# Five edits to a kernel of attention, Mamba and two expert mixtures: search bounds, a gate, a step's magnitude, and the order of the start

## Chip, cores and metric

The kernel runs on one core of a Trainium2 chip, with its five engines: TensorE (PE; PEld is its loading of weights), VectorE (DVE), ScalarE (ACT), GpSimd (POOL) and SyncE (SP), which only starts DMA transfers here. The metric is the device time of one execution in microseconds (us), and of several runs the median.

## What is computed

Eight sequences x[b] (512 rows of 128 numbers, float32) pass two layers, each of them modulated by six vectors per sequence that come from `silu(c) @ wmod`; the third and sixth are forced away from zero (`sign * max(|g|, 0.25)`).

Layer 0: layer norm and modulation, then attention with 8 heads of 16. In every row of 512 scores the largest `top_k = 102` are multiplied by 1.24 before pooling, a small convolution and the softmax. Then a mixture of eight experts (top 2, all of them computed for all rows) with `silu`.

Layer 1: layer norm and modulation, then a Mamba block, in which the step is `delta = softplus(dt + dt_b)`, followed by a scan over 16 states. Then a second mixture of eight experts, where each row goes to two experts with a capacity of 153 rows: `o = silu(h * g) @ w_proj + b_proj` with `h = x @ w_fc + b_fc` and `g = x @ w_gate + b_gate`, and the result is multiplied by the sixth vector of the layer.

## The kernel before, in words

**Two chains.** One chain (`att`) does attention of sequence b + 1 while the other (`rest`) does the mixture, Mamba and second mixture of sequence b. Each step of the work is a Python generator per engine, which yields estimates of its time in microseconds and the semaphores that it waits for; `weave` runs through them at build time, always emits the instruction whose start by these estimates is the earliest, and between equal starts the chain that is further behind its share (its total work, 532.0 and 467.5, stands in the call). So every engine has one fixed order of instructions in which both chains are mixed.

**The search.** A sequence has 32 tiles of 128 rows of scores, 4096 rows in all, each held as float16 with unit variance. For every row a threshold t is looked for above which between 94 and 101 scores lie (`WIN_LO`, `WIN_HI`; MIDDLE is 97.5). There are five rounds. In each the scores at or above t are counted, on VectorE (`dve_search`, L763) and for 8 or 14 tiles on ScalarE by Sign (`act_search`, L745). After each of the first four rounds t is moved in the rows that are outside: after the first two by `(count - 97.5) / 143` (L787 to L789), after the third and fourth along the chord between the two bounds of the row, `lo_tc` (the last t with too many above it) and `hi_tc` (the last with too few), each a pair of threshold and count (L793 to L801). `dve_guess` sets the bounds at first to (-30, 512) and (30, 0). In `dve_choice` the exact rank is then taken from the eight largest scores below t (L897, L904).

**The path for rows that are still outside.** `dve_ranks` sums the flags of the last count. If any row is outside, VectorE forms all 32 masks of the sequence again (L874 to L877), and in `dve_choice` each tile that has such a row takes 13 maxima of eight and 12 replacements instead of one maximum (L909 to L914).

**Mamba's step.** `dve_mamba` adds `dt_b` to the two halves of the product in PSUM (L1461) and takes the absolute value of both halves in one instruction (L1465); `act_mamba`, which has copied the rows of B and C before that (`keptB`, L1427), takes exp of minus that (L1432) and ln (L1436), and VectorE puts softplus together from them (L1469 to L1480).

**The second mixture.** In `act_experts1`, `dve_experts1` and `pe_experts1` each of 8 experts has four chunks of up-projection. ScalarE adds the bias (`hid`, L1783), VectorE forms the product h * g (L1824), ScalarE takes tanh of half of it (L1792), VectorE forms `(tanh + 1) * product` (L1831), PE projects down (L1759) and ScalarE scales by half of the sixth vector (`gbh`, L1798).

**The start.** `dve_setup` waits for PE's modulation products and forms the modulations of both layers (L370 to L383). All engines wait for that (`ready`) before their first step in the weave. GpSimd builds the one-hot matrices (`pool_one_hots`, L335 to L340) as its first work in the weave, and then takes the first inverse roots of the layer norm (L465), for which VectorE waits before L458.

Of the kernel before, what the change touches and what calls it, by code (L numbers as in the profile page):

```python
# [11 lines left out]
B, S, D = 8, 512, 128  # L12
# [30 lines left out]
MIDDLE = (WIN_LO + WIN_HI) / 2.0  # L43
FULL = (TOPK + 7) // 8
# [47 lines left out]
def emit(nc, ctx, A, out):  # L92
# [45 lines left out]
    gbh = sb("gbh", [P, B]); gbb = sb("gbb", [P, B, E])  # L138
    wiped, turnedP, gbs = sig("wiped", 5, 16), sig("turnedP", 3), sig("gbs", 4)
# [137 lines left out]
    soft, softe, logged, stepped, zeroed = sig("soft"), sig("softe"), sig("logged"), sig("stepped"), sig("zeroed")  # L277
# [6 lines left out]
    tanhs, doubled, down1, resd = (sig(n, E) for n in ("tanhs", "doubled", "down1", "resd"))  # L284
# [72 lines left out]
    def dve_setup():  # L357
# [9 lines left out]
        ready.up(dve.tensor_scalar(wts["bq"][:], wts["bq"][:], SCALE, None, ALU.mult))  # L367
        for l in range(2):
            dve.wait_ge(*modp.at(0, l))
            od.up(dve.tensor_copy(modT[l][:], att.bank[l][:, 0:6 * B].rearrange("p (j b) -> p b j", b=B))); od.settle()  # L370
            for j in (1, 4):
                od.up(dve.tensor_scalar(modT[l][:, :, j:j + 1], modT[l][:, :, j:j + 1], 1.0, None, ALU.add))
            od.settle()
            od.up(dve.tensor_scalar(sgn[:], modT[l][:], 0.0, 2.0, ALU.is_ge, ALU.mult)); od.settle()
            od.up(dve.tensor_scalar(sgn[:], sgn[:], 1.0, None, ALU.subtract)); od.settle()
            od.up(dve.tensor_tensor(stA[:], modT[l][:], sgn[:], ALU.mult)); od.settle()
            od.up(dve.tensor_scalar(stA[:], stA[:], 0.25, None, ALU.max)); od.settle()
            od.up(dve.tensor_tensor(modT[l][:, :, 2:3], stA[:, :, 2:3], sgn[:, :, 2:3], ALU.mult))
            ready.up(dve.tensor_tensor(modT[l][:, :, 5:6], stA[:, :, 5:6], sgn[:, :, 5:6], ALU.mult))
            od.settle()  # L380
# [4 lines left out]
    def pe_late():  # L385
# [7 lines left out]
        yield gbs.at(0, 2)  # L393
        pe.wait_ge(*gbs.at(0, 2))
# [7 lines left out]
    def dve_late():  # L402

        gbs.up(dve.tensor_scalar(gbh[:], modT[1][:, :, 5], 0.5, None, ALU.mult))
# [14 lines left out]
    def started(eng):  # L419

        eng.wait_ge(*built.all(0))
        eng.wait_ge(*cleared.all(0))
        eng.wait_ge(*ready.all(0))
        eng.wait_ge(*loaded.all(0))
# [19 lines left out]
    def dve_norm(w, b, k, src):  # L444
# [9 lines left out]
        yield 0.21  # L454
        yield w.rooted.at(b, k)
# [161 lines left out]
    def dve_rows(b):  # L617
        yield xin[b % 3].at(b // 3)
        dve.wait_ge(*xin[b % 3].at(b // 3))
        if b:  # L620
            yield counted.at(b - 1)
            dve.wait_ge(*counted.at(b - 1))
        yield from dve_norm(att, b, 0, xr[b % 3])
# [125 lines left out]
    def dve_search(b):  # L749
# [4 lines left out]
        for k in range(ROUNDS):  # L754
# [31 lines left out]
            if k < 2:  # L786
# [74 lines left out]
    def dve_ranks(b):  # L861
# [11 lines left out]
        with dve.If(rare > 0):  # L873
            n = dve_rare(dve.copy_predicated(tc[:, 0], over, hi_tc[:, 0]), 1)  # L874
            n = dve_rare(dve.copy_predicated(tc[:, 1], over, hi_tc[:, 1]), n)
            for i in range(TILES):
# [57 lines left out]
    def dve_guess(b):  # L934
        for w, n, v in ((lo_tc, 0, -30.0), (lo_tc, 1, float(S)), (hi_tc, 0, 30.0), (hi_tc, 1, 0.0)):
            od.up(dve.memset(w[:, n, :], v))
# [431 lines left out]
    def pe_mamba(b):  # L1368
# [10 lines left out]
        for m in range(DC):  # L1379
            yield xed.at(b, DC - 1)  # L1380
            pe.wait_ge(*xed.at(b, DC - 1))
            if m == 0:
                yield split_in.all(b)
                pe.wait_ge(*split_in.all(b))
                if b == 0:
                    yield gbs.at(0, 3)
                    pe.wait_ge(*gbs.at(0, 3))
# [13 lines left out]
    def act_mamba(b):  # L1401
# [27 lines left out]
        yield soft.at(b)  # L1429
        act.wait_ge(*soft.at(b))  # L1430
        e = dtx.rearrange("p k t -> p (k t)")
        softe.up(act.activation(e, e, ACT.Exp, scale=-1.0))  # L1432
# [6 lines left out]
    def dve_mamba(b):  # L1439
# [18 lines left out]
        for m in range(DC):  # L1458
            yield dt_ps.at(b, m)
            dve.wait_ge(*dt_ps.at(b, m))  # L1460
            od.up(dve.tensor_scalar(yz[m], bk[m][:], wts["dt_b"][:, m:m + 1], None, ALU.add))  # L1461
            yield 0.78
        v, e, q = (t.rearrange("p k t -> p (k t)") for t in (hg2[:], dtx, hfc2[:]))
        od.settle()
        soft.up(dve.scalar_tensor_tensor(e, v, -1.0, v, ALU.mult, ALU.max))  # L1465
        yield 1.27
# [263 lines left out]
    def pe_experts1(b):  # L1730
        bk, n_all = rest.bank, E * FC
        for n in range(STEPS1):
# [16 lines left out]
            if n >= 7 and (n - 7) % FC == 0 and (n - 7) // FC < E:  # L1749
                e = (n - 7) // FC  # L1750
                yield doubled.at(b, e)
                pe.wait_ge(*doubled.at(b, e))
# [19 lines left out]
    def act_experts1(b):  # L1772
        bk, n_all = rest.bank, E * FC
        yield gbs.at(0, 1)
        act.wait_ge(*gbs.at(0, 1))
        for n in range(STEPS1):
# [8 lines left out]
            if n >= 4 and (n - 4) % FC == 0 and (n - 4) // FC < E:  # L1785
# [6 lines left out]
                tanhs.up(act.activation(acts[e % 2], prods[e % 2], ACT.Tanh, scale=0.5))  # L1792
                yield 0.62
            if n >= 8 and (n - 8) % FC == 0 and (n - 8) // FC < E:
# [4 lines left out]
                                       bias=gbb[:, b, e:e + 1], scale=gbh[:, b:b + 1]))  # L1799
# [14 lines left out]
    def dve_experts1(b):  # L1814
        bk, n_all = rest.bank, E * FC
        for n in range(STEPS1):
            if n < n_all:
# [3 lines left out]
                if c == 0 and e >= 2:  # L1821
                    yield doubled.at(b, e - 2)
                    dve.wait_ge(*doubled.at(b, e - 2))
# [3 lines left out]
            if n >= 5 and (n - 5) % FC == 0 and (n - 5) // FC < E:  # L1827
                e = (n - 5) // FC
                yield tanhs.at(b, e)
                dve.wait_ge(*tanhs.at(b, e))  # L1830
                doubled.up(dve.scalar_tensor_tensor(acts[e % 2], acts[e % 2], 1.0, prods[e % 2], ALU.add, ALU.mult))  # L1831
                yield 0.73
# [158 lines left out]
    def dve_mixtures():  # L1991
        yield gbs.at(0, 1)
# [25 lines left out]
    def pool_rest():  # L2018
        pool_one_hots()
        yield 20.0  # L2020
# [128 lines left out]
```

## Time and profile before

| what | us |
|---|---|
| median of 3 runs | 3255.71 (3254.84 to 3260.02) |
| the profiled execution, its own time | 3258.22 |
| its span in the trace | 3257.0 |
| mean granted clock of TensorE | 0.814 of full speed |

| engine | busy us | share of the span |
|---|---|---|
| PE | 2246.6 | 69% |
| DVE | 2622.8 | 81% |
| ACT | 1554.5 | 48% |
| POOL | 1230.0 | 38% |

The span runs from the first to the last instruction of the trace. Busy time doesn't count waits; an engine that is busy for 81% of the whole may be busy for nearly all of one stage and wait in another. L12 is line 12 of the kernel before.

### The profile page before, as it was taken

The page shows a single profiled execution, that of the slowest core. Times are in us where ns is not written, and L with a number is a line of the kernel's source. Part 1 is how long each engine was busy: PE and PEld are TensorE (multiplying, and loading weights), DVE is VectorE, ACT ScalarE, POOL GpSimd, SP SyncE. Part 2 cuts the span into 40 slices and gives each one's busy share as a digit, 9 for nine tenths or more (in the row PEclk, how much of TensorE's full clock was granted, in tenths as well). Part 3 has the DMA queues.
Part 4 walks back from the last instruction along what each step waited for, and adds up shares of the span by engine and source line. Part 5 has one row for each costly group of instructions (what it writes and reads, how often), then busy time and mean ns, then how long its engine had stood idle before and what let it go on. Part 6 is the DMA issues. An engine that isn't in the chain of part 4 may idle for free.

```text
span 3257.0 us, 34429 instructions
## 1 busy us (share of the span) xinstructions
PE 2246.6 (69%) x8767; PEld 1152.6 (35%) x8767; DVE 2622.8 (81%) x6653; ACT 1554.5 (48%) x3348; POOL 1230.0 (38%) x1118
## 2 busy tenths in 40 slices
PE   4168296866758777777868668586868768658644
PEld 2015132543225432444225422244324433335213
DVE  5974888889889897889889898988989797954482
ACT  3306633664136743577246832467326752634322
POOL 1020063613435144532545144441636134533461
PEclk7578597887869889788979779797979789779757
DMA  3011012232122212223123211223122321313222
GB/s 96 0 29 27 0 46 78 77 78 59 47 71 81 80 52 65 88 63 98 53 77 82 83 49 55 70 71 95 49 71 82 74 76 40 101 36 110 74 68 90
DMA packets 137464, 215.15 MB, mean 66 GB/s; under 512 B 17872, under 2 KB 57440, under 8 KB 134112
## 3 DMA queue, kind: packets, MB, share of 16 engines
q1 hardware_dynamic: 133088, 203.88, 22.3%
q0 software_dynamic: 4096, 8.40, 0.9%
q14 instruction: 209, 1.71, 0.2%
q8 instruction: 71, 1.16, 0.2%
HBM read 190.06 MB, written 22.15 MB: 65 GB/s over the span
## 4 chain that ended last, share of the span: by engine, by line
DVE 40%; PE 27%; issue 16%; ACT 5%; POOL 5%; DMA 3%; DVEq 2%; SPq 1%; POOLq 0%; ACTq 0%
DVE wmask L763 12%; PE ps_att L1014 4%; PE ps_rest L1293 4%; PE ps_rest L1303 3%; DVE best L897 3%; DVE hg L1574 2%; PE ps_att L1025 2%; DVE hfc L1562 2%; PE ps_rest L1519 2%; DVEq L899 2%; DMA qk<-bounce 1%; POOL gat L1602 1%; PE ps_rest L1389 1%; DMA cols<-slots 1%; PE ps_att L842 1%
## 5 line engine op out<-in xcount | busy, mean ns | idle before, releaser
L763 DVE TENSOR_SCALAR_CACHE_REDUCE wmask<-z,tc 128x512 bf16<-128x512 f16 x640 | 439.2, 742 | 24.7 <-ACT z L730 21.8
L1328 ACT ACTIVATE sil<-ps_rest,w_b1T 128x512 f32<-128x512 f32 x256 | 175.6, 687 | 478.3 <-PE ps_rest L1303 448.4
L1363 POOL TENSOR_TENSOR gat<-sil,cbs 128x512 f32<-128x512 f32 x256 | 324.8, 1270 | 159.8 <-PE ps_rest L1293 101.9
L931 POOL TENSOR_SCALAR wmask<-wmask 128x512 bf16<-128x512 bf16 x256 | 161.1, 629 | 429.7 <-DVE wmask L888 419.4
L1014 PE MATMUL ps_att<-z,Vp 128*32 128x128 f32 x2048 | 283.6, 286 | 28.0 <-DVE z L1086 28.0
L1303 PE MATMUL ps_rest<-rest_hT,WF 128*128 128x512 f32 x512 | 286.5, 647 | 2.7 <-ACT sil L1328 2.7
L1615 POOL TENSOR_TENSOR rest_c<-rest_c,hg 128x512 f32<-128x512 f32 x128 | 162.2, 1267 | 327.8 <-DVE hg L1574 327.8
L696 PE MATMUL ps_att<-qk 128*128 128x512 bf16 x512 | 232.6, 475 | 67.1 <-DVE g_rank L879 29.8
L1293 PE MATMUL ps_rest<-gat,WP 128*128 128x512 f32 x512 | 272.9, 616 | 7.3 <-POOL gat L1363 6.7
L1014 PEld LDWEIGHTS ps_att<-z,Vp 128*32 128x32 f32 x2048 | 210.1, 114 | 137.3 <-issue 117.1
L1519 PE MATMUL ps_rest<-hg,ident 128*128 128x512 f32 x256 | 180.3, 794 | 112.1 <-DVE hg L1574 111.5
L1542 ACT ACTIVATE ps_rest<-cols,Aneg 128x512 f32<-128x512 f32 x256 | 175.5, 688 | 165.6 <-DVE hfc L1562 152.7
L1064 DVE CUSTOM_DVE_ANT_0 z<-ps_att,wmask 128x512 f32<-128x512 f32 x256 | 174.8, 683 | 87.2 <-PE ps_att L1002 76.2
L1574 DVE TENSOR_TENSOR hg<-hfc,ccs 128x512 f32<-128x512 f32 x256 | 223.9, 877 | 4.7 <-POOL rest_c L1615 4.6
L1602 POOL TENSOR_TENSOR gat<-cols,cbs 128x512 f32<-128x512 f32 x128 | 185.6, 1450 | 110.5 <-DVE cols L1480 102.6
L465 POOL TENSOR_TENSOR rest_rstd<-rest_vpe,halfs 128x4 f32<-128x4 f32 x40 | 40.7, 1019 | 481.4 <-DVE rest_vpe L453 481.4
L897 DVE MAX8 best<-ps_att 128x8 f32<-128x512 f32 x256 | 177.2, 692 | 53.1 <-PE ps_att L826 44.7
L888 DVE SCALAR_TENSOR_TENSOR wmask<-ps_att,g_v,wmask 128x512 bf16<-128x512 f32 x256 | 192.1, 750 | 24.9 <-DVE pick L904 17.3
L1025 PE MATMUL ps_att<-ident,z 128*128 128x128 f32 x1024 | 174.1, 295 | 32.0 <-ACT z L1052 29.9
L1043 ACT ACTIVATE z<-z,nmx 128x512 f32<-128x512 f32 x256 | 185.0, 723 | 8.6
L1745 PE MATMUL ps_rest<-cols,WF 128*128 128x153 f32 x512 | 133.6, 345 | 67.8 <-DVE gat L1824 33.3
L1602 POOL TENSOR_TENSOR rest_c<-cols,cbs 128x512 f32<-128x512 f32 x128 | 175.3, 1370 | 0.0
(361 smaller groups left out, 5101.7 us busy)
## 6 DMA issues: line engine op xcount, KB each, us to landing
cbs<-spreads SPq DMA_DIRECT2D x128, 256.0 KB, 3.7
ccs<-spreads SPq DMA_DIRECT2D x128, 256.0 KB, 3.4
WF<-in_w SPq DMA_DIRECT2D x64, 256.0 KB, 2.6
WP<-in_w SPq DMA_DIRECT2D x64, 256.0 KB, 2.7
WF<-in_wfc SPq DMA_DIRECT2D x64, 256.0 KB, 2.6
WG<-in_wgate SPq DMA_DIRECT2D x64, 256.0 KB, 3.0
WP<-in_wproj SPq DMA_DIRECT2D x64, 256.0 KB, 3.4
qk<-bounce SPq DMA_DIRECT2D x32, 384.0 KB, 5.5
```

The costliest lines, as they stand in the source:

```text
L696: return pe.matmul(bank[:], qs[:, h, j * P:(j + 1) * P], ks[:, h, :], start=True, stop=stop)
L763: od.up(dve.tensor_scalar(wmask[:, i, :], z_at[i], tc[:, 0, i:i + 1], None, ALU.is_ge, ALU.add, accum_out=tc[:, 1, i:i + 1]))
L888: masked.up(dve.scalar_tensor_tensor(wmask[:, i - 1, :], xbank[(i - 1) % 3][:], g_["v"][:, i - 1:i], wmask[:, i - 1, :], ALU.is_ge, ALU.add))
L897: od.up(dve.max(best[u][:, 0:8], xbank[i % 3][:]))
L1014: mm = pe.matmul(obank[o:o + 32, a * P:(a + 1) * P], Vp[:, kc, h, :], pT[u][:, kc, :], start=kc == 0, stop=kc == NT - 1)
L1025: mm = pe.transpose(in_tiles(tbank)[:, kc, :], prob[n % 2][:, kc * P:(kc + 1) * P], ident[:])
L1293: down0.up(pe.matmul(bk[3][:], W2[e % 2][:, c, :], gat[(n - 3) % 2], start=False, stop=False))
L1303: up0.up(pe.matmul(bk[n % 2][:], W1[e % 2][:, c * P:(c + 1) * P], rest.hT[:], start=True, stop=True))
L1363: weighed0.up(pool.tensor_tensor(gat[m % 2], sil[m % 2], cbs[e % 2][:], ALU.mult))
L1519: summedY.up(pe.matmul(bk[2][:], ident[:], hc[0], start=False, stop=False))
L1574: seen.up(dve.tensor_tensor(hc[k], hs[k], ccs[s % 3][:], ALU.mult))
L1602: inputs.up(pool.tensor_tensor(dBx[2 * k + s % 2], dtx[:, k, :], cbs[s % 4][:], ALU.mult))
```

## The change

- **Search:** the bounds are set at first to threshold and count pairs that lie on lines of slope 100 through (0.87, 97.5): (-30, 3184.5) and (30, -2815.5). The chord is used after the second round too (`k < 1` instead of `k < 2`). On the path for rows outside, a count that was taken from a bound is cut off at zero below.
- **Gate:** ScalarE takes Silu of the product instead of Tanh of its half; VectorE's instruction after it goes, and so does the half in `gbh`.
- **Step:** ScalarE adds `dt_b` (Identity) and takes the magnitude (Abs), two instructions for each half, after `keptB` and before exp; VectorE's three instructions go.
- **Start:** the modulations are formed inside the first layer norm, between its variance and the wait for GpSimd's roots; only PE and ACT wait for `ready` at their start. The one-hot matrices move from the weave to the setup. The first chain's work in the call is 525.0.

```diff
+FAR = 30.0
+STEEP = 100.0
...
     def dve_setup():
...
         ready.up(dve.tensor_scalar(wts["bq"][:], wts["bq"][:], SCALE, None, ALU.mult))
+
+    def dve_modulations():
+
         for l in range(2):
...
     def dve_late():
-        gbs.up(dve.tensor_scalar(gbh[:], modT[1][:, :, 5], 0.5, None, ALU.mult))
...
     def started(eng):
         eng.wait_ge(*built.all(0))
         eng.wait_ge(*cleared.all(0))
-        eng.wait_ge(*ready.all(0))
+        if eng in (pe, act):
+            eng.wait_ge(*ready.all(0))
...
-    def dve_norm(w, b, k, src):
+    def dve_norm(w, b, k, src, meanwhile=None):
...
         w.var.up(dve.tensor_scalar(w.vpe[:], w.mv[:, :, 1], LN_EPS, None, ALU.add))
         yield 0.21
+        if meanwhile:
+            meanwhile()
+            yield 5.0
         yield w.rooted.at(b, k)
...
-        yield from dve_norm(att, b, 0, xr[b % 3])
+        yield from dve_norm(att, b, 0, xr[b % 3], None if b else dve_modulations)
...
-            if k < 2:
+            if k < 1:
                 od.up(dve.tensor_scalar(v["tn"], c, -MIDDLE, SLOPE, ALU.add, ALU.mult)); od.settle()
...
             n = dve_rare(dve.copy_predicated(tc[:, 1], over, hi_tc[:, 1]), n)
+            n = dve_rare(dve.tensor_scalar(tc[:, 1], tc[:, 1], 0.0, None, ALU.max), n)
...
     def dve_guess(b):
-        for w, n, v in ((lo_tc, 0, -30.0), (lo_tc, 1, float(S)), (hi_tc, 0, 30.0), (hi_tc, 1, 0.0)):
+
+        for w, n, v in ((lo_tc, 0, -FAR), (lo_tc, 1, MIDDLE + STEEP * (FAR + GUESS)), (hi_tc, 0, FAR), (hi_tc, 1, MIDDLE - STEEP * (FAR - GUESS))):
...
     def act_mamba(b):
...
-        yield soft.at(b)
-        act.wait_ge(*soft.at(b))
         e = dtx.rearrange("p k t -> p (k t)")
+        for m in range(DC):
+            yield dt_ps.at(b, m)
+            act.wait_ge(*dt_ps.at(b, m))
+            soft.up(act.activation(yz[m], bk[m][:], ACT.Identity, bias=wts["dt_b"][:, m:m + 1]))
+            yield 0.73
+            soft.up(act.activation(dtx[:, m, :], bk[m][:], ACT.Abs, bias=wts["dt_b"][:, m:m + 1]))
+            yield 0.73
+        yield soft.all(b)
+        act.wait_ge(*soft.all(b))
         softe.up(act.activation(e, e, ACT.Exp, scale=-1.0))
...
     def dve_mamba(b):
...
-        for m in range(DC):
-            yield dt_ps.at(b, m)
-            dve.wait_ge(*dt_ps.at(b, m))
-            od.up(dve.tensor_scalar(yz[m], bk[m][:], wts["dt_b"][:, m:m + 1], None, ALU.add))
-            yield 0.78
         v, e, q = (t.rearrange("p k t -> p (k t)") for t in (hg2[:], dtx, hfc2[:]))
-        od.settle()
-        soft.up(dve.scalar_tensor_tensor(e, v, -1.0, v, ALU.mult, ALU.max))
-        yield 1.27
...
     def act_experts1(b):
...
-                tanhs.up(act.activation(acts[e % 2], prods[e % 2], ACT.Tanh, scale=0.5))
+                swished.up(act.activation(acts[e % 2], prods[e % 2], ACT.Silu))
...
-                                       bias=gbb[:, b, e:e + 1], scale=gbh[:, b:b + 1]))
+                                       bias=gbb[:, b, e:e + 1], scale=modT[1][:, b, 5:6]))
...
     def dve_experts1(b):
...
-            if n >= 5 and (n - 5) % FC == 0 and (n - 5) // FC < E:
-                e = (n - 5) // FC
-                yield tanhs.at(b, e)
-                dve.wait_ge(*tanhs.at(b, e))
-                doubled.up(dve.scalar_tensor_tensor(acts[e % 2], acts[e % 2], 1.0, prods[e % 2], ALU.add, ALU.mult))
-                yield 0.73
...
     def pool_rest():
-        pool_one_hots()
-        yield 20.0
...
-    sp_setup(); pool_setup(); act_setup(); pe_setup(); dve_setup()
+    sp_setup(); pool_setup(); pool_one_hots(); act_setup(); pe_setup(); dve_setup()
...
-    weave(((532.0, 0.0, (("pe", pe_rest()), ("act", act_rest()), ("dve", dve_rest()), ("pool", pool_rest()), ("sp", sp_rest()),
+    weave(((525.0, 0.0, (("pe", pe_rest()), ("act", act_rest()), ("dve", dve_rest()), ("pool", pool_rest()), ("sp", sp_rest()),
```

Where PE and VectorE waited for `doubled`, they wait for `swished` now; the numbers of the signal `gbs` move up by one.

## Rows read from the trace of the kernel before

**Rows 1.** The page's first part: busy time, share and instructions of each engine.
```profile
PE 2246.6 (69%) x8767; PEld 1152.6 (35%) x8767; DVE 2622.8 (81%) x6653; ACT 1554.5 (48%) x3348; POOL 1230.0 (38%) x1118
```
**Rows 2.** Windows, one per sequence: stretch, length, busy of PE, PEld, DVE, ACT, POOL.
```profile
406.00:779.00 373.00, 286.69 (x1112) 149.09 (x1113) 315.62 (x782) 199.15 (x426) 157.56 (x140) 0.85 0.25 70
779.00:1174.00 395.00, 277.67 (x1091) 144.16 (x1091) 346.49 (x867) 192.70 (x418) 147.72 (x133) 0.81 0.24 67
1174.00:1538.00 364.00, 278.05 (x1101) 143.79 (x1100) 317.49 (x796) 195.25 (x422) 159.07 (x141) 0.86 0.26 74
1538.00:1900.00 362.00, 268.78 (x1083) 140.46 (x1082) 323.22 (x793) 191.32 (x416) 146.49 (x131) 0.86 0.25 72
1900.00:2295.00 395.00, 278.98 (x1102) 143.06 (x1101) 348.31 (x871) 194.75 (x421) 158.30 (x141) 0.84 0.24 68
2295.00:2664.00 369.00, 280.29 (x1097) 144.38 (x1096) 321.79 (x797) 194.27 (x420) 153.43 (x137) 0.85 0.26 72
```
**Rows 3.** One line's instructions (L909): count, shortest/median/longest ns, first and last start.
```profile
L909 DVE COPY att_c<-ps_att x2: 691/691/691, 883.1 to 2028.2; 128x512 f32<-128x512 f32 x2
```
**Rows 4.** Timeline of DVE around the path for rows outside: start, duration.
```profile
803.17 0.20 DVE L874 COPY_PREDICATED tc<-gi_over,hi_tc 128x32 f32<-128x32 int32 x1 [0.78 <-DVE flag L870]
...
817.28 0.18 DVE L879 TENSOR_SCALAR g_rank<-tc 128x32 f32<-128x32 f32 x1
...
903.22 0.69 DVE L922 TENSOR_TENSOR att_c<-KT,ps_att 32x512 f32<-32x512 f32 x1
```
**Rows 5.** Timeline of DVE in two moves of the search's threshold.
```profile
1095.07 0.18 DVE L787 TENSOR_SCALAR g_tn<-tc 128x32 f32<-128x32 f32 x1
...
1095.51 0.20 DVE L803 COPY_PREDICATED tc<-gi_over,g_tn 128x32 f32<-128x32 int32 x1
...
1149.95 0.22 DVE L793 TENSOR_TENSOR d_tc<-lo_tc,hi_tc 128x64 f32<-128x64 f32 x1
...
1151.26 0.80 DVE L1831 SCALAR_TENSOR_TENSOR hfc<-hfc,gat 128x612 f32<-128x612 f32 x1
```
**Rows 6.** Groups of DVE by line and shape: count, busy us, mean ns.
```profile
L1831 DVE SCALAR_TENSOR_TENSOR hfc<-hfc,gat 128x612 f32<-128x612 f32 x32 | 25.3, 791 | 1.0 <-ACT hfc L1792 0.8
```
**Rows 7.** Windows inside one second mixture (1095 to 1160), columns as in rows 2.
```profile
1110.00:1120.00 10.00, 8.28 (x49) 6.24 (x48) 9.96 (x30) 7.62 (x21) 0.00 (x0) 1.00 0.46 133
```
**Rows 8.** Timeline of ACT from that mixture to the next Silu.
```profile
1138.14 0.23 ACT L1216 ACTIVATE sm_p<-sm_t 128x32 f32<-128x32 f32 x1
...
1140.70 0.70 ACT L1792 ACTIVATE sil<-hg 128x612 f32<-128x612 f32 x1
...
1164.17 1.28 ACT L1328 ACT_TABLE_LOAD   x1
```
**Rows 9.** Timeline of DVE where Mamba's step is formed.
```profile
1287.67 0.75 DVE L1461 TENSOR_SCALAR hg<-ps_rest,w_dt_b 128x512 f32<-128x512 f32 x1 [1.05 <-PE ps_rest L1389]
1288.46 1.22 DVE L1465 SCALAR_TENSOR_TENSOR cols<-hg 128x1024 f32<-128x1024 f32 x1
```
**Rows 10.** Timeline of ACT at the same place.
```profile
1289.43 0.59 ACT L1427 ACTIVATE rest_hT<-ps_rest 32x512 f32<-32x512 f32 x1 [7.32 <-PE ps_rest L1393]
1290.03 1.28 ACT L1432 ACT_TABLE_LOAD   x1
1291.33 1.06 ACT L1432 ACTIVATE cols<-cols 128x1024 f32<-128x1024 f32 x1
```
**Rows 11.** Group of ACT: Identity with a bias from PSUM, count, busy us, mean ns.
```profile
L602 ACT ACTIVATE QT<-ps_att,w_bq 128x512 f32<-128x512 f32 x8 | 5.5, 687 | 12.7 <-PE ps_att L534 12.7
```
**Rows 12.** Timeline of the start, DVE and POOL.
```profile
19.47 0.23 DVE L383 TENSOR_SCALAR gbo<-modT,bo 128x8 f32<-128x8 f32 x1
...
19.91 0.95 POOL L335 MEMSET onehot<- 96x1024 bf16 x1 [14.34 <-DVE gbo L383]
...
21.21 0.17 DVE L453 TENSOR_SCALAR att_vpe<-att_mv 128x4 f32<-128x4 f32 x1
...
27.18 1.11 DVE L458 TENSOR_SCALAR att_nrm<-xr,att_mv,att_rstd 128x128 f32<-128x128 f32 x4 [5.80 <-POOL att_rstd L465]
```

More of the change, by code:

```diff
@@ L137, in emit @@
     gbo = sb("gbo", [P, B]); bo2 = sb("bo2", [P, 1])
-    gbh = sb("gbh", [P, B]); gbb = sb("gbb", [P, B, E])
-    wiped, turnedP, gbs = sig("wiped", 5, 16), sig("turnedP", 3), sig("gbs", 4)
+    gbb = sb("gbb", [P, B, E])
+    wiped, turnedP, gbs = sig("wiped", 5, 16), sig("turnedP", 3), sig("gbs", 3)
     Aneg = sb("Aneg", [P, DC, NS])
@@ L276, in emit @@
     dt_ps = sig("dt_ps", 2)
-    soft, softe, logged, stepped, zeroed = sig("soft"), sig("softe"), sig("logged"), sig("stepped"), sig("zeroed")
+    soft, softe, logged, stepped, zeroed = sig("soft", 2 * DC), sig("softe"), sig("logged"), sig("stepped"), sig("zeroed")
     keptB, outB, spreadB, spreadC = sig("keptB"), sig("outB", 1, 16), [sig(f"spreadB{i}", NS // 4, 16) for i in range(4)], [sig(f"spreadC{i}", (NS + 2 - i) // 3, 16) for i in range(3)]
@@ L283, in emit @@
     up1, kept1, joined = (sig(n, E * FC) for n in ("up1", "kept1", "joined"))
-    tanhs, doubled, down1, resd = (sig(n, E) for n in ("tanhs", "doubled", "down1", "resd"))
+    swished, down1, resd = (sig(n, E) for n in ("swished", "down1", "resd"))
     res_ps, res_rows, stored, fetched = sig("res_ps", 3), sig("res_rows", 3), sig("stored", 1, 16), sig("fetched", PICKS, 16)
@@ L392, in pe_late @@
         yield 1.5
-        yield gbs.at(0, 2)
-        pe.wait_ge(*gbs.at(0, 2))
+        yield gbs.at(0, 1)
+        pe.wait_ge(*gbs.at(0, 1))
         for k in range(DC):
@@ L1385, in pe_mamba @@
                 if b == 0:
-                    yield gbs.at(0, 3)
-                    pe.wait_ge(*gbs.at(0, 3))
+                    yield gbs.at(0, 2)
+                    pe.wait_ge(*gbs.at(0, 2))
             for k in range(DC):
@@ L1750, in pe_experts1 @@
                 e = (n - 7) // FC
-                yield doubled.at(b, e)
-                pe.wait_ge(*doubled.at(b, e))
+                yield swished.at(b, e)
+                pe.wait_ge(*swished.at(b, e))
                 yield down_at(b, 1, e)
@@ L1773, in act_experts1 @@
         bk, n_all = rest.bank, E * FC
-        yield gbs.at(0, 1)
-        act.wait_ge(*gbs.at(0, 1))
+        yield gbs.at(0)
+        act.wait_ge(*gbs.at(0))
         for n in range(STEPS1):
@@ L1821, in dve_experts1 @@
                 if c == 0 and e >= 2:
-                    yield doubled.at(b, e - 2)
-                    dve.wait_ge(*doubled.at(b, e - 2))
+                    yield swished.at(b, e - 2)
+                    dve.wait_ge(*swished.at(b, e - 2))
                 joined.up(dve.scalar_tensor_tensor(prods[e % 2][:, c * CAP:(c + 1) * CAP], bk[n % 2][:, CAP:2 * CAP],
@@ L1991, in dve_mixtures @@
     def dve_mixtures():
-        yield gbs.at(0, 1)
+        yield gbs.at(0)
         for b in every:
```

## The prediction

> **What bounds the kernel now.** I read the busy shares first: VectorE is busy for 2622.8 us, 81% of the span, PE for 69% [rows 1]. A mean over stages says little, so I next cut the span at the start of each sequence's last count round, as the chain in order of time gives it. These windows hold one sequence's attention beside the previous one's mixtures and Mamba [rows 2]. VectorE is busy in them for 85 to 89%, PE for some 70 to 77%. Four windows last 373, 364, 362 and 369 us, 367 on average; two last 395. VectorE's busy time is 319.5 us on average in the four and 347.4 in the two: 27.9 us more work made the window 28 us longer. That is the reading on which most of this rests: in this stage time follows VectorE's work nearly one to one, although 13% of it are waits.
>
> What the two long windows have more is the path for rows that are still outside. Its first copy ran twice, at 883.1 and 2028.2 [rows 3], so two of eight sequences took the path, and with one tile each.
>
> **The change part by part.**
>
> *Rows outside.* In the first of the two sequences the masks are formed again from 803.17 to 817.28, 14.1 us, and the tile's 13 maxima take from 883.1 to 903.22, 20.1 us [rows 3, 4]: 34.2 us of VectorE, of which 28 show in the window, since other work catches up. If nobody takes the path, that is 2 x 28 = **-56 us** (at most 2 x 34.2 = -68). Whether anybody does is no matter of time but of the rows' numbers, and the trace doesn't show those. I argue it so. A row whose count is still above 101 after two moves, say 103, has no upper bound but (30, 0). Its chord then moves t by (103 - 97.5) x 29 / 103 = 1.55, where 5.5 / 143 = 0.04 was wanted, and nearly all scores drop out; with, say, 8 left the next chord has a slope of 95 / 1.55 = 61 and moves by 0.09, which at 143 scores per unit drops 13 scores where 2 to 9 are wanted. That was its last move. With the new bounds the first chord has a slope of 100, drops about 8 scores, and leaves a row that misses narrowly between two close bounds, with two more chords to come. So just the rows that failed by the old bounds are served. In 32,768 rows two tiles failed; I take it that none does.
>
> *One chord more.* The move after the second round gets five instructions for two. Up to the copy that follows, two take 1095.51 - 1095.07 = 0.44 us, and five take 1151.26 - 1149.95 = 1.31 us, other work left out [rows 5]. That is 0.87 us of VectorE in a series in which each instruction waits for the one before, 8 times: **+7 us** (0 where another chain's work fills the gaps, 7 at most).
>
> *The gate.* VectorE loses one instruction of 0.79 us for each expert (two lines of 32, of which one stands in [rows 6]): 6.3 us in each sequence. The second mixture runs beside the search, and there VectorE is busy for 9.96 of 10 us, ScalarE for 7.62 [rows 7], so this comes off nearly whole. ScalarE pays with table loads. Between the second mixture's tanh and the next Silu there is one load now, 1.28 us at 1164.17; exp of the next sequence's router, at 1138.14, lies among the tanh without one [rows 8]. With Silu in place of tanh the order becomes Silu, exp, Silu: a load at each of the three turns and none at 1164, two more in each sequence, 2.56 us. They stop the biases queued behind them (L1783), for which VectorE's products wait, as well as ScalarE's share of the counts. What of it reaches VectorE lies between 0 and 2.56; I take 1.8, near the upper end, since VectorE has hardly a gap there. So -4.5 us in each of the 7 sequences with a search beside the mixture, **-31.5 us** (bounds: -44 if the loads are hidden, 0 if ScalarE sets the pace instead). For the last sequence, between -6.3 (all eight show) and +1.3 (its one load shows), I take nothing: no search stands beside it, so VectorE has gaps that cover the instruction; without this cover it would cost the 6.3. The half in `gbh` goes once, and the cut-off at zero stands only on the path that I take to be gone: nothing.
>
> After the load of 1.28 us at 1290.03 the exp begins 0.02 us after its end [rows 10], so I count loads at that. The Trainium skill, ScalarE: Activation LUTs (What ACT_TABLE_LOAD costs; Table sets), keeps exp and tanh in one set and prices every switch at 1283 ns and a drain of about 1380 ns, 2.66 us; the trace agrees with the first part and shows no second. By that figure, an estimate, two switches cost 5.3 us and the gate would bring only 1.0 us in a sequence, the sum some 24 us less.
>
> *Mamba's step.* VectorE loses two additions of 0.75 us and a magnitude of 1.22 us, 2.7 us in each sequence; but they end at 1289.68 [rows 9], before ScalarE is done with the rows of B and C at 1290.02 [rows 10]. So they delay nothing there. ScalarE puts four instructions of about 0.69 us (the nearest row: Identity with a bias from PSUM [rows 11]), overlapping by a little, between that copy and exp's table load: about 2.7 us on the path from the projection to the scan, and behind them in the same queue wait the sums of attention (L853) and the logarithm, and through those PE's folding, VectorE's softplus and GpSimd's inputs. Bounds: +21 us if all of it shows 8 times, -22 if VectorE's relief shows instead. I take +1 us each, **+8 us**: both effects are of one size, and the delay is on a chain that waits there while VectorE, at 87%, has other work.
>
> *The start.* Now VectorE's modulations end at 19.47 + 0.23 = 19.70 [rows 12]; GpSimd, released by them, builds one-hot matrices from 19.91 on; VectorE's variance is ready at 21.38 and the normalisation waits until 27.18, 5.80 us of it for the roots. With the matrices built in the setup, the variance taken before the modulations, and the roots taken meanwhile, the normalisation can begin when the modulations end, since these still wait for PE's products: 27.18 - 19.75 = **-7.4 us** (bounds -7.4 and -5.8, the wait alone). GpSimd's matrices move past nothing: they stand behind its own setup, in which it has been idle for 14.34 us. SyncE's next transfers stand behind its own setup in its queue, so what it no longer waits for starts none of them earlier. All work follows from this chain, so it stays to the end.
>
> *The order.* New estimates and the new work of the first chain make `weave` mix the chains anew. The four like windows differ by 11 us by order alone, about 5 in the mean; over seven that is about 13 either way. I take 0.
>
> *Sum.* -56 + 7 - 31.5 + 8 - 7.4 = -79.9 us. The profiled execution took 3258.2, 2.5 above the median; 3258.2 - 79.9 = 3178.3, less 2.5 is 3175.8: **3176 us**.
>
> **Rivals.**
>
> 1. *Some rows still fail.* The edit of the bounds then doesn't do what it says. For it: no row of the trace shows why those two tiles failed; a row with scattered scores near the rank may miss by any chord. Against it: six sequences have none even with the old bounds. One sequence left gives 3176 + 28 = 3204, both 3232. Chance 0.10.
> 2. *ScalarE sets the pace.* It gets 2.7 us for the step and 2.6 us of loads in each sequence, where its instructions stand between PE and VectorE. If the loads eat the whole gain of the gate (0 for -31.5) and the step costs its full 21 us for 8, the sum is -35.4 and the time 3220. Against it: it is busy for about half of the windows [rows 2]. Chance 0.10. The Trainium skill's price for a switch (the page named above) points this way, and lands between this and the forecast, at about 3200.
> 3. *Slower, by the search.* A first chord with the slope of 100 in place of 143 oversteps, and leaves rows outside that the old second step caught. Every sequence that takes the path costs 28 us. Without the path's gain the other parts bring 24 us, so the point is one sequence more than now: with three the time is 3176 + 84 = 3260, with four 3288. For it: the chord comes a round earlier, on rows that had no need of it. Against it: two more chords follow, between near bounds. Chance 0.04.
>
> **How the numbers follow.** The forecast has 0.76, the rivals 0.10, 0.10 and 0.04. The forecast's own range goes from 3152 (the path's full 34 us twice, hidden loads, less the order's 13 in part) to 3200. The range of 8 in 10 takes in one sequence left on the path and a part of the second rival: 3150 to 3212; outside lie the third rival, both sequences left, the worse half of the second, and the edges of the forecast, together about 0.2. A difference of 0.2%, 6.5 us, is about what can be told from no change. Forecast and the first two rivals are all faster by more; the third has 0.02 for about three sequences and 0.02 for more, and 0.02 goes to what I haven't seen: faster 0.94, same 0.02, slower 0.04.
>
> **What would show it.** Right: no instruction on lines L874 to L914 but the first maximum, and six windows of one length, near 360 us, where two had 395; a start with the first normalisation near 19.8; 15 table loads more on ScalarE (two in each of seven mixtures, one in the last); busy time of VectorE in the windows lower by about 8 us. Wrong: windows of 367 us without the path would mean that the gate brings nothing; maxima in thirteens would mean that the bounds don't hold the rows; exp of Mamba's step more than 2 us later after the copy of B and C, with the scan's start as much later and the window no shorter, would mean that the step costs its full price.

## The result, and the profile after

The changed kernel takes 3229.97 us in the median (3224.29 to 3236.92, 4 runs) against 3255.28 us for the kernel before: a ratio of 0.9924, 95% interval 0.9906 to 0.9943. It is faster by 25 us, where 80 were forecast, and lies outside the range given. The profiled execution took 3230.36 us. Line numbers are those of the kernel named; the edits shift them by some ten lines.

The page of the changed kernel, busy time and the chain that ended last:
```profile
PE 2230.6 (69%) x8658; PEld 1165.2 (36%) x8767; DVE 2521.2 (78%) x6440; ACT 1586.1 (49%) x3395; POOL 1225.0 (38%) x1118
...
DVE 35%; PE 23%; issue 19%; ACT 9%; POOL 6%; DMA 2%; another core or an unknown queue 2%; DVEq 2%; SPq 1%; POOLq 0%; ACTq 0%
```
Against [rows 1] VectorE lost 101.6 us of work and ScalarE gained 31.6; the time fell by 25.

The groups of its instructions, two lines of ScalarE's table loads and VectorE's first maxima:
```profile
L1801 ACT ACT_TABLE_LOAD x15 | 19.2, 1283 | 0.3
...
L1226 ACT ACT_TABLE_LOAD x7 | 9.0, 1283 | 0.1
...
L906 DVE MAX8 best<-ps_att 128x8 f32<-128x512 f32 x256 | 177.1, 692 | 44.3 <-PE ps_att L834 39.6 <-issue 4.4
```
There is one maximum for each of the 256 tiles and no copy of a tile as in [rows 3]: nobody takes the path for rows outside any more. ScalarE loads 49 tables where it loaded 34, the 15 more that were counted.

Windows of the changed kernel, cut as in [rows 2] at each sequence's last count round:
```profile
405.60:767.70 362.10, 276.62 (x1088) 146.35 (x1100) 309.71 (x780) 198.85 (x427) 155.43 (x138) 0.87 0.26 72
767.70:1128.90 361.20, 271.46 (x1083) 141.35 (x1095) 314.35 (x787) 197.75 (x426) 152.25 (x137) 0.88 0.27 74
1128.90:1502.00 373.10, 279.35 (x1087) 146.52 (x1099) 314.74 (x791) 198.85 (x426) 153.37 (x139) 0.85 0.26 72
1502.00:1886.80 384.80, 276.86 (x1078) 146.82 (x1092) 316.77 (x790) 197.61 (x424) 152.22 (x137) 0.83 0.24 69
1886.80:2264.50 377.70, 274.36 (x1078) 143.74 (x1092) 313.94 (x785) 196.84 (x424) 151.49 (x137) 0.86 0.26 70
2264.50:2642.60 378.10, 281.39 (x1077) 150.22 (x1091) 315.15 (x787) 197.28 (x424) 151.71 (x137) 0.84 0.26 70
```
The two long windows of 395 are gone, but the six are 372.8 us on average, where the four undisturbed ones of before had 367. VectorE has 314.1 us of work in them, 5.4 less than in those four (319.5). Less work on the engine that was held to be the pace, and longer windows: this the forecast can't explain. Of its own signs, the missing path and the 15 loads came true; windows near 360 us and 8 us less work did not.

VectorE's waits in the changed kernel (what waited, for what: us in total, times, longest):
```profile
DVE hg L1833 <- ACT hfc L1792: 82.8, 55, 20.9
...
DVE gat L1833 <- ACT hfc L1792: 54.6, 50, 5.1
```
The same in the kernel before:
```profile
DVE hg L1824 <- ACT hfc L1783: 57.7, 36, 21.4
...
DVE gat L1824 <- ACT hfc L1783: 14.4, 19, 1.4
```
VectorE's product of the second mixture waits 65.3 us more for ScalarE's bias (137.4 for 72.1). This is where the experiments look.

### The profile page after: what moved, and what is told of

Same layout as the page of the kernel before. It is cut to its first block, busy times and chain, and to the rows that moved or that the text cites. A ratio compares the mean times of both kernels' runs of the same rounds, so it can differ in the third digit from the quotient of the medians.

```text
span 3229.1 us, 34137 instructions
## 1 busy us (share of the span) xinstructions
PE 2230.6 (69%) x8658; PEld 1165.2 (36%) x8767; DVE 2521.2 (78%) x6440; ACT 1586.1 (49%) x3395; POOL 1225.0 (38%) x1118
## 4 chain that ended last, share of the span: by engine, by line
DVE 35%; PE 23%; issue 19%; ACT 9%; POOL 6%; DMA 2%; another core or an unknown queue 2%; DVEq 2%; SPq 1%; POOLq 0%; ACTq 0%
DVE wmask L771 12%; PE ps_att L1024 3%; DVE hg L1583 3%; DVE best L906 3%; DVE hfc L1571 2%; ACT wmask L753 2%; PE ps_rest L1313 2%; PE ps_rest L1303 2%; POOL gat L1611 2%; PE ps_att L1035 2%; DVEq L908 1%; PE ps_rest L1754 1%; PE ps_rest L1768 1%; PE ps_rest L1528 1%
## 5 line engine op out<-in xcount | busy, mean ns | idle before, releaser
L1313 PE MATMUL ps_rest<-rest_hT,WF 128*128 128x512 f32 x512 | 294.1, 662 | 34.0 <-ACT sil L1338 26.1
L704 PE MATMUL ps_att<-qk 128*128 128x512 bf16 x477 | 205.1, 441 | 54.0 <-DMA qk<-bounce 27.0
L850 PE MATMUL ps_att<-wmask,Qpad 128*64 128x512 bf16 x256 | 110.1, 442 | 140.1 <-POOL wmask L940 127.8
```

Of the source, the lines that this page charges most:

```text
L704: return pe.matmul(bank[:], qs[:, h, j * P:(j + 1) * P], ks[:, h, :], start=True, stop=stop)
L1313: up0.up(pe.matmul(bk[n % 2][:], W1[e % 2][:, c * P:(c + 1) * P], rest.hT[:], start=True, stop=True))
```

## Experiments

Each kernel is the kernel before with the edit shown, with the order of the rest kept as it was on every engine (in the two kernels with 12 tiles the planner made a new one, the same in both), and is compared with the kernel before on the same chip (3252 to 3259 us). Ratios have 95% intervals in brackets. The diffs show the main lines of an edit; `...` stands for lines left out. `fresh.append(x)` gives the planner the signal of an instruction that is no longer there, which is how the order is kept.

### Which part brings what

**All of the change in the order of before (f_all).** All five edits are in it, but the planner sees the old estimates (532.0 in the call stays too), so the rest keeps its order. One place of many:
```diff
...
-                doubled.up(dve.scalar_tensor_tensor(acts[e % 2], acts[e % 2], 1.0, prods[e % 2], ALU.add, ALU.mult))
+                fresh.append(doubled)
                 yield 0.73
...
```


> All five edits, but every engine keeps the order of the kernel before: the planner is given the old estimates, so only the edited instructions differ. Theory A, the new order ate the gain: the edits are worth about what the sum said, 3255 - 80, so 3165 to 3190. Theory B, ScalarE's additions (loads, Mamba's four instructions) ate it: the old order changes little and it takes 3215 to 3235, as the changed kernel does.

Measured: 3228.20 us, 0.9908 [0.9886, 0.9931]. The changed kernel has 0.9924, so the new order is worth nothing that can be told (the two intervals overlap), and the parts can be tried in the old one.

**The search alone (f_search).**
```diff
-            if k < 2:
+            if k == 1:
+                od.settle()
+                od.up(dve.tensor_tensor(d_tc[:], lo_tc[:], hi_tc[:], ALU.subtract)); od.settle()
...
+            elif k < 2:
...
-        for w, n, v in ((lo_tc, 0, -30.0), (lo_tc, 1, float(S)), (hi_tc, 0, 30.0), (hi_tc, 1, 0.0)):
+        for w, n, v in ((lo_tc, 0, -FAR), (lo_tc, 1, MIDDLE + STEEP * (FAR + GUESS)), (hi_tc, 0, FAR), (hi_tc, 1, MIDDLE - STEEP * (FAR - GUESS))):
```
The five instructions of the chord stand in the place of the second round's two.

> Only the search bounds and the earlier chord, old order. Both theories: no sequence takes the path for rows outside, -56 us for the path and +7 for the chord, so 3200 to 3212, and all six middle windows near 367 us. If the path's time was covered by other work in part, 3215 to 3235.

Measured: 3199.86 us, 0.9827 [0.9804, 0.9851], that is -56 us. Two of its windows:
```profile
781.48:1145.44 363.96, 279.69 (x1103) 148.53 (x1103) 317.69 (x798) 194.49 (x421) 151.52 (x137) 0.85 0.26 73
...
1875.66:2239.96 364.30, 278.64 (x1100) 143.61 (x1099) 318.39 (x799) 194.19 (x420) 157.45 (x141) 0.86 0.27 74
```
These two had 395 [rows 2]; now they are as long as their neighbours. One part alone is 30 us faster than the whole change, so other parts cost time.

**The gate alone (f_gate).**
```diff
-    tanhs.up(act.activation(acts[e % 2], prods[e % 2], ACT.Tanh, scale=0.5))
+    tanhs.up(act.activation(acts[e % 2], prods[e % 2], ACT.Silu))
...
-    doubled.up(dve.scalar_tensor_tensor(acts[e % 2], acts[e % 2], 1.0, prods[e % 2], ALU.add, ALU.mult))
+    fresh.append(doubled)
```


> Only Silu for tanh and VectorE's instruction, old order. Theory A: -31 us, 3218 to 3230, with 15 table loads more. Theory B: the loads eat it, 3250 to 3260.

Measured: 3272.45 us, 1.0051 [1.0033, 1.0070], +17 us where -31.5 was forecast.

**The step alone (f_step).**
```diff
+            soft.up(act.activation(yz[m], bk[m][:], ACT.Identity, bias=wts["dt_b"][:, m:m + 1]))
+            soft.up(act.activation(dtx[:, m, :], bk[m][:], ACT.Abs, bias=wts["dt_b"][:, m:m + 1]))
...
-            od.up(dve.tensor_scalar(yz[m], bk[m][:], wts["dt_b"][:, m:m + 1], None, ALU.add))
...
-        soft.up(dve.scalar_tensor_tensor(e, v, -1.0, v, ALU.mult, ALU.max))
```


> Only Mamba's step on ScalarE, old order. Theory A: +1 us per sequence, 3255 to 3267. Theory B: the full 2.7 us on the path in each sequence, 3272 to 3285.

Measured: 3278.91 us, 1.0063 [1.0040, 1.0086], +20 us. ScalarE's timeline in this kernel, the same place as [rows 10]:
```profile
1289.62 0.59 ACT L1427 ACTIVATE rest_hT<-ps_rest 32x512 f32<-32x512 f32 x1 [7.28 <-PE ps_rest L1393]
1290.11 0.66 ACT L1432 ACTIVATE hg<-ps_rest,w_dt_b 128x512 f32<-128x512 f32 x1
1290.68 0.66 ACT L1433 ACTIVATE cols<-ps_rest,w_dt_b 128x512 f32<-128x512 f32 x1
...
1292.50 1.28 ACT L1436 ACT_TABLE_LOAD   x1
```
From the copy to the load it takes 2.88 us, where it took 0.60 [rows 10]: 2.28 us, 8 times 18 us.

**The start alone (f_start).** Run later, beside the combination below.
```diff
+        if meanwhile:
+            meanwhile()
...
-        pool_one_hots()
...
-    sp_setup(); pool_setup(); act_setup(); pe_setup(); dve_setup()
+    sp_setup(); pool_setup(); pool_one_hots(); act_setup(); pe_setup(); dve_setup()
```


> The start alone, in the order of the kernel before: one-hot matrices in GpSimd's setup, modulations formed inside the first normalisation. The prediction's term: the normalisation begins at about 19.8 instead of 27.2 us, and as all work follows from it, the time falls by 7.4 us, to a ratio of 0.9977. Rival: the first windows start some 9 us earlier and later waits give it back, a ratio of 0.9985 to 1.000.

Measured: 3245.86 us, 0.9981 [0.9970, 0.9993], -6 us. VectorE's timeline there shows the step that was forecast:
```profile
19.84 0.23 DVE L385 TENSOR_SCALAR gbo<-modT,bo 128x8 f32<-128x8 f32 x1
19.98 1.11 DVE L463 TENSOR_SCALAR att_nrm<-xr,att_mv,att_rstd 128x128 f32<-128x128 f32 x4
```
The normalisation begins with the last modulation and no wait, 7.20 us earlier than in [rows 12].

The four add up to -56 + 17 + 20 - 6 = -25 us. The change brings that, and in the order of before (f_all) it is 30, each to some 7 us. The sum is known to some 13 only, so the parts add as far as can be told.

### Why the gate costs time

**VectorE's instruction left out, tanh kept (g_noload).**
```diff
-    doubled.up(dve.scalar_tensor_tensor(acts[e % 2], acts[e % 2], 1.0, prods[e % 2], ALU.add, ALU.mult))
+    fresh.append(doubled)
```


> Old order; VectorE's instruction after the gate is left out and ScalarE keeps tanh, so no table load is added (this leaves the factor tanh + 1 times the product out of the computation). If the loads are what ate the gate's gain, 3215 to 3230. If VectorE was only one of two paces in that stage and ScalarE's queue is the other right behind it, the missing instruction turns into waits for the biases (L1783) and the time stays within 8 us of before.

Measured: 3239.45 us, 0.9965 [0.9953, 0.9977], -11 us. VectorE's busy time falls by 39.7 us, from 2622.8 to 2583.1; the 64 records add up to 50.5, but records of neighbours overlap.

**Silu in tanh's place, VectorE's instruction kept (g_loads).**
```diff
-    tanhs.up(act.activation(acts[e % 2], prods[e % 2], ACT.Tanh, scale=0.5))
+    tanhs.up(act.activation(acts[e % 2], prods[e % 2], ACT.Silu))
```


> Old order; Silu in place of tanh, with VectorE's instruction kept (the gate's formula is another one than the reference's). Only the 15 table loads are added. If the loads are on the path, 15 x 1.28 = 19 us longer, and more if they stop others; if they lie beside other work, no change.

Measured: 3277.93 us, 1.0082 [1.0065, 1.0099], +27 us. -11 + 27 = +16 is the gate's +17: the two halves add. Both are off, then: 39.7 us less work on VectorE bring 11, and 15 loads of 1.283 us, 19.2 us, cost 27 (21 to 32).

**Fewer tiles counted by ScalarE (b12, g_noload12).** If ScalarE's queue stood right behind VectorE, taking counts from it should bring out what VectorE had lost. The edit is made once in the kernel before and once in g_noload.
```diff
-SIGNS = (8, 14, 14, 14, 0)
+SIGNS = (8, 12, 12, 12, 0)
```


> The kernel before with two tiles fewer counted by ScalarE in each of the three middle rounds (12 for 14), and by VectorE instead: in a sequence six tiles of 0.74 + 0.08 us more on VectorE (40 us in eight) and six of 0.71 + 0.19 us less on ScalarE (43 us). VectorE alone as the pace: some +35 us, 1.011. ScalarE close behind it: part of that comes back, +10 to +30 us.

> The kernel that leaves out VectorE's instruction after tanh (so the gate has lost its factor tanh + 1, a part of the computation), with 12 for 14 tiles counted by ScalarE in the middle rounds. Leaving out the instruction took 11 us of the 50 that VectorE was relieved of. If ScalarE's queue held back the other 40, the 43 us taken from it now let VectorE's relief show: this kernel stands 25 to 45 us below the kernel before with 12 tiles, and no more than some 10 us above the one with 14 tiles and the instruction left out (3239). If VectorE alone is the pace and the 40 us went elsewhere (PE, the order), it stands about 11 us below the kernel with 12 tiles, and some 35 above 3239.

Measured: 3298.96 us, 1.0142 [1.0122, 1.0163], and 3284.32 us, 1.0091 [1.0075, 1.0108]. VectorE's busy time rose by 42 us in the first and 48 in the second, and ScalarE's fell by 34 in both (the expected 43 was a sum of overlapping records); the time rose by 46 us in the one and 41 to 45 in the other. The second stands some 15 us below the first, hardly more than without this edit. So ScalarE's load is not what held the gain back; that theory falls. VectorE's added counts showed whole, as far as the new order lets one tell, while its instruction of the mixture showed by a quarter.

**One turn of the mixture shortened (s_bias0, s_bias, s_pe0, s_pe).** A chunk goes from PE's two products through ScalarE's bias and VectorE's product back to PE, which waits until one of two banks is free. The first two shorten the bias, without and with VectorE's instruction left out; the others PE's second product.
```diff
-    act.activation(hid[n % 2], bk[n % 2][:, 0:CAP], ACT.Identity,
+    act.activation(hid[n % 2][:, 0:16], bk[n % 2][:, 0:16], ACT.Identity,
...
```
```diff
-    pe.matmul(bk[n % 2][:, CAP:2 * CAP], WG[e % 2][:, c * P:(c + 1) * P], x,
+    pe.matmul(bk[n % 2][:, CAP:CAP + 16], WG[e % 2][:, c * P:(c + 1) * P], x[:, 0:16],
...
```


> The kernel before with ScalarE's bias of the second mixture taken on 16 of 153 columns (the other columns are left out of the computation). A bias takes 0.39 us, a small activation 0.23, so each of 256 turns is some 0.16 us shorter and ScalarE is relieved of about 40 us. VectorE is busy for 97% of this stage, so in either theory little shows: -12 to 0 us.

> The same short bias in the kernel without VectorE's instruction after tanh (two parts of the computation left out: the factor tanh + 1, and 137 of 153 columns of the bias). If the stage goes by the round PE, bias, product, PE: the 0.16 us show in most turns now, 15 to 40 us under the kernel that only leaves out the instruction (ratio 0.9965), at 0.984 to 0.992. If PE alone sets the pace, or the time is lost behind the stage: within 6 us of it.

> The kernel before with PE's second product of each turn (the gate's) on 16 of 153 columns, the rest left out of the computation: 0.42 us for two passes go to some 0.2, so 256 turns shorter by about 0.2 us and PE relieved of some 50 us. VectorE at 97%: -15 to 0 us.

> The same short product in the kernel without VectorE's instruction after tanh (both parts left out). By the round, or by PE alone: 20 to 50 us under the kernel that only leaves out the instruction, at 0.980 to 0.990. If the time is lost behind the stage: within 6 us of it.

Measured: s_bias0 3247.76 us, 0.9985 [0.9972, 0.9998]; s_bias 3229.38, 0.9920 [0.9894, 0.9945]; s_pe0 3276.58, 1.0067 [1.0041, 1.0093]; s_pe 3247.80, 0.9987 [0.9973, 1.0001].

The bias: -5 us while VectorE has its instruction, and some 10 (by the medians) to 15 (by the ratios) under g_noload without it, at the lower edge of what the round of turns says. Their intervals, of 4 and 9 us either way, touch. Windows over all eight second mixtures, from the first to the last product on VectorE, add up like this in the kernel before, s_bias0, g_noload and s_bias:
```profile
sum 348.08, PE 274.17 PEld 232.35 DVE 305.88 ACT 255.76 POOL 14.11; mean PE 34.27 PEld 29.04 DVE 38.23 ACT 31.97 POOL 1.76
...
sum 343.13, PE 274.91 PEld 235.21 DVE 304.47 ACT 230.26 POOL 14.10; mean PE 34.36 PEld 29.40 DVE 38.06 ACT 28.78 POOL 1.76
...
sum 333.09, PE 259.44 PEld 225.38 DVE 271.21 ACT 252.96 POOL 14.11; mean PE 32.43 PEld 28.17 DVE 33.90 ACT 31.62 POOL 1.76
...
sum 327.75, PE 265.43 PEld 233.13 DVE 270.23 ACT 227.94 POOL 14.09; mean PE 33.18 PEld 29.14 DVE 33.78 ACT 28.49 POOL 1.76
```
The short bias takes 5.0 us off these windows with VectorE's instruction and 5.3 without it. So in the stage itself it is worth the same either way, and what s_bias brings beyond that doesn't come from there: the pair doesn't confirm the round.

PE's products went the other way: with less to do on PE the kernel is 24 us *slower* (s_pe0), and 7 us slower than g_noload (s_pe). Windows over two second mixtures show why, from the first to the last product on VectorE: one beside a search, and the last of all, beside which no other chain runs (columns as in [rows 2], the clock being the third from the end). First the kernel before:
```profile
1100.19:1150.03 49.84, 36.63 (x209) 30.89 (x207) 47.94 (x164) 36.79 (x100) 2.01 (x2) 0.92 0.34 106
...
3196.10:3231.68 35.58, 30.36 (x177) 25.57 (x177) 16.36 (x39) 17.75 (x44) 0.00 (x0) 0.94 0.43 133
```
The kernel with PE's short product (s_pe0):
```profile
1098.94:1151.29 52.35, 40.82 (x209) 37.89 (x208) 48.29 (x164) 37.07 (x100) 2.01 (x2) 0.73 0.31 101
3206.11:3248.17 42.06, 38.86 (x174) 37.24 (x174) 16.43 (x39) 17.57 (x44) 0.00 (x0) 0.62 0.36 113
```
The granted clock falls from 0.94 to 0.62 of full speed in the last mixture, between the levels of 2.4 and 1.2 GHz, and PE is busy for 38.86 us with less work, for 30.36 before. In the other seven mixtures it is 0.72 to 0.85, for 0.92 to 0.97 before. So this pair can't tell the round from PE alone; it shows that in this stage the clock is itself a term.

The same windows of the kernel without VectorE's instruction (g_noload):
```profile
1097.75:1145.10 47.35, 34.03 (x209) 29.05 (x207) 43.57 (x157) 36.58 (x100) 2.01 (x2) 0.93 0.35 111
...
3179.59:3213.36 33.77, 27.92 (x178) 24.13 (x177) 12.06 (x32) 17.74 (x44) 0.00 (x0) 0.98 0.44 140
```
and of the kernel with the gate alone (f_gate):
```profile
1099.81:1151.02 51.21, 37.57 (x209) 33.41 (x207) 43.81 (x157) 41.10 (x103) 2.01 (x2) 0.83 0.34 102
...
3207.86:3243.15 35.29, 28.02 (x178) 24.24 (x177) 11.96 (x32) 18.99 (x45) 0.00 (x0) 0.98 0.41 134
```
Read the last windows first. No search stands there, VectorE is busy for 16.36 of 35.58 us, and the mixture still takes 35.58: that long do the turns and PE need by themselves, with PE busy for 85% of it. Beside a search VectorE has 47.94 of 49.84 us. Taking 4.37 us from it (43.57) shortens the stage by 2.49. The six mixtures beside a search become shorter by 1.3 to 2.8 us each, 12.3 in all, where VectorE has 26 us less to do in them. The rest becomes waits. Over all eight VectorE is idle for 19.7 us more, and its waits for the bias are 16.7 longer (57.7 and 14.4 before):
```profile
DVE hg L1824 <- ACT hfc L1783: 61.3, 47, 20.8
DVE gat L1824 <- ACT hfc L1783: 27.5, 46, 1.2
```
Then the loads: with VectorE at 43.81 as in g_noload, ScalarE's 41.10 for 36.58 makes the stage 51.21 for 47.35, 3.86 us longer for 4.52 more of ScalarE, and the clock 0.83 for 0.93. PE needs 37.57 us for the same 209 instructions for which it needed 34.03. This mixture has the largest fall of the clock; in the other seven it is 0.00 to 0.09. The eight mixtures together take 24.6 us longer in f_gate than in g_noload, 1.6 us a load. With VectorE's instruction kept they take 18.5 us longer in g_loads than before, 1.2 a load, so that there the stage shows no more than the loads themselves.

### The step at another place, and what is best

**ScalarE's four instructions ahead of the copy of B and C (f_step2).**
```diff
+        for m in range(DC):
+            soft.up(act.activation(yz[m], bk[m][:], ACT.Identity, bias=wts["dt_b"][:, m:m + 1]))
+            soft.up(act.activation(dtx[:, m, :], bk[m][:], ACT.Abs, bias=wts["dt_b"][:, m:m + 1]))
         keptB.up(act.activation(rowsBC, bk[2][0:2 * NS, :], ACT.Copy))
```


> Old order; Mamba's step on ScalarE, but its four instructions before the copy of B and C instead of behind it, each pair as soon as its half of the product is there, while PE still multiplies. If the 2.3 us per sequence were the place in the queue and not the move itself, the gap from copy to logarithm is again 4.5 us and the time 3235 to 3258. If ScalarE's time costs wherever it stands, 3270 to 3280.

Measured: 3250.37 us, 0.9994 [0.9983, 1.0005]. ScalarE's timeline there:
```profile
1287.22 0.68 ACT L1429 ACTIVATE cols<-ps_rest,w_dt_b 128x512 f32<-128x512 f32 x1
1288.47 0.59 ACT L1432 ACTIVATE rest_hT<-ps_rest 32x512 f32<-32x512 f32 x1 [0.57 <-PE ps_rest L1393]
1289.07 1.28 ACT L1437 ACT_TABLE_LOAD   x1
```
The four stand in the time in which ScalarE waited 7.32 us for the copy's input [rows 10]; the copy still waits for PE (0.57 us), and the load follows it after 0.60 us again. Together with VectorE's 2.7 us less in each sequence the move brings nothing: -2 us, give or take 4.

**Search, start and that step (best2); search and start (best1).** The edits are those of f_search and f_start, in best2 that of f_step2 too.
```diff
-            if k < 2:
+            if k == 1:
...
+            elif k < 2:
...
+        if meanwhile:
+            meanwhile()
```


> Old order; search bounds, start, and the step before the copy; tanh and VectorE's gate as before. By the parts: -56 for the search, -6 for the start, 0 to -15 for the step: 3180 to 3196, faster than both kernels. If the parts lean on one another, up to 3210.

> Search and start, nothing else of the change, in the order of the kernel before. If the start is worth its 7.4 us at the end: about 57 + 7 us under the kernel before, a ratio of 0.980. If it is given back later: 0.9825, as with the search alone. That kernel with the step's four instructions put ahead of the copy of B and C had 0.9819 [0.98, 0.9837]; no difference from it is expected.

Measured: best2 3193.71 us, 0.9819 [0.9800, 0.9837]; best1 3183.79 us, 0.9790 [0.9775, 0.9805]. best1 beats both kernels, by 69 and some 45 us, and comes within 8 us of the forecast's 3176 with two of the four parts. The two ran on different chips and their intervals touch, so whether the moved step costs a few us beside the other parts stays open.

## Why the prediction was wrong

- **Rows outside and the chord: right.** -56 + 7 = -49 was the sum for both; -56 was measured, and nobody takes the path. Whether the chord costs less than 7 or the path more than 28 a sequence wasn't told apart.
- **The gate: the step that failed.** It said that VectorE's instruction "comes off nearly whole" because VectorE is busy for 9.96 of 10 us and ScalarE for 7.62 [rows 7]. The instruction is worth 11 us where 44 were credited (g_noload), the loads cost 27 for the 1.8 x 7 = 12.6 taken (g_loads), and -31.5 became +17, outside the bounds of -44 and 0. A busy share of 99.6% in one stretch of 10 us was read as if VectorE alone were the pace; in the same row PE is busy for 8.28. What VectorE lost turned into waits for the other engines of the turn, and 1.3 to 2.8 us of it showed in each mixture beside a search. The last sequence's mixture, in the same trace of before, hinted at that: 35.58 us without any search. As a bound it is too wide to have told the size: beside a search, at 44 to 50 us, it leaves 8 to 14 us to be gained in a sequence, more than the 6.3 that were credited.
- **Two readings in the gate's sum were off besides.** The search stands beside six mixtures and not seven: the last count of the search begins at 2684.8, and the seventh mixture runs from 2931.44 to 2967.81 with VectorE busy for 23.17 of 36.37 us, so -4.5 would have been counted six times (-27). And an instruction's 0.79 us overlaps its neighbours; VectorE's busy time falls by 5.0 us in a sequence, not 6.3. Both are small beside the 48 us by which the term missed.
- **The reading of the windows** behind it, that time follows VectorE's work one to one, holds for work on the search's chain: 27.9 us of the path made 28 us, 42 us of counts 46 (in a new order). It was carried over to an instruction of the other chain, which waits for PE and ScalarE at each turn.
- **The loads: counted rightly, priced too low.** They are 15, of 1.283 us each. The bound of 2.56 us in a sequence was no bound: 26.7 / 15 is 1.8 us a load (1.4 to 2.1). PE waits with the bias. In f_gate PE's first products wait 72.8 us for VectorE's, in the kernel before 58.4. The windows suggest the clock as a carrier of what exceeds 1.283 (0.83 for 0.93, PE 37.57 us for 34.03 in the mixture where it fell most); no run held the clock still, so that is argued and not shown. The Trainium skill, ScalarE: Activation LUTs (What ACT_TABLE_LOAD costs), adds a drain of about 1380 ns to each switch. No row shows it as time of ScalarE, and the 1.8 us lie below its 2.66 and nearer to the row's 1.28.
- **The step: mis-sized.** +8 was the sum, +20 was measured, at the upper bound of 21. The forecast offset it by VectorE's relief "of one size"; that relief bought nothing (f_step2): VectorE's three instructions had ended before ScalarE's copy, as the same paragraph said. The prediction's own sign for the full price, exp more than 2 us later after the copy, came: 2.28.
- **The start: right.** -7.4 forecast, -6 measured (-2 to -10), the normalisation at 19.98 in the run of it alone.
- **The order: right**, worth nothing.
- **The rivals.** The second, with the gate at 0 and the step at its full price, gave 3220, with a chance of 0.10, and was right in direction for both parts. Its reason was not: ScalarE's load isn't the pace (g_noload12); where its instructions stand in the queue and in the turns is what costs. The first gave 3232 with both sequences left, nearer to the 3230 measured, but that is chance: no sequence took the path. The third had nothing to it.

What stays open is how the stage is shared between the turns and PE, and so why just a quarter of VectorE's instruction shows. Three banks for the chunks would tell, and weren't tried. The shortened bias doesn't decide it: the stage became 5 us shorter with VectorE's instruction and without it.

## What to carry to other kernels

A busy share of 99% in a stage doesn't tell what removed work brings: 39.7 us less on VectorE brought 11 here, while 42 us more on it cost 46 (in another order). The same stage where that engine has little else to do (the last pass of a pipeline) warns that other engines stand close behind, and gives a rough bound; how much comes is only told by leaving the instruction out. A switch of ScalarE's tables between instructions for which PE waits in turn cost more here than the load's own time (27 us for 19.2), so try a change of function first where it adds no load. An instruction moved onto an engine goes where that engine is already waiting, ahead of the awaited instruction and not behind it.

## What the runs showed of the hardware that was not expected

Less work on TensorE made the same kernel slower. PE's timeline in the last second mixture, the kernel before:
```profile
3216.02 0.53 PE L1745 MATMUL ps_rest<-cols,WF 128*128 128x153 f32 x2 [0.46 <-DVE hg L1824]
3216.38 0.42 PE L1747 MATMUL ps_rest<-cols,WG 128*128 128x153 f32 x2
```
and with the second product on 16 columns (s_pe0):
```profile
3216.50 0.88 PE L1745 MATMUL ps_rest<-cols,WF 128*128 128x153 f32 x2
3217.17 0.45 PE L1747 MATMUL ps_rest<-cols,WG 128*128 128x16 f32 x2
```
The untouched product of 153 columns takes 0.88 us for 0.53 (before, PE had just waited; without a wait it is 0.42), and the one of 16 columns 0.45 for the 0.42 of 153. In this stretch the granted clock is 0.62 where it was 0.94; what PE did before it fell is the same train of products, with a tenth of the columns in every second one. Over the whole run the clock fell from 0.814 to 0.791, and the time rose by 24 us. s_pe has 0.794 where g_noload has 0.814, and is slower too. That the smaller products lower the clock rests on these two pairs; why they do isn't shown.
